# Last attention stage of a two-layer decoder: the negated row maxima move from VectorE to ScalarE

**Profiler page.** The page is one execution under the profiler, slowest core; times in us unless marked ns, Lnnn a source line. Parts: engine busy times, 40 slices in busy tenths (PEclk is TensorE's granted clock), DMA queues, the critical chain, the costliest instruction groups (busy, mean ns, idle before and its releaser), DMA issues. The chain is left out here.

```text
span 2594.1 us, 53062 instructions
## 1 busy us (share of the span) xinstructions
PE 1983.5 (76%) x17102; PEld 1512.1 (58%) x17103; DVE 1652.4 (64%) x5862; ACT 1440.9 (56%) x3660; POOL 578.8 (22%) x670
## 2 busy tenths in 40 slices
PE   4898898768999987999999956776776765077730
PEld 3555565465676766888888844554544544066530
DVE  1444444444776764666666639999999996456652
ACT  1777777515998973555555526666666661234320
POOL 1000000011100101111111102222222223773656
PEclk7999999857999997999999976666666665589975
DMA  4000000060000000000000000000000001565532
GB/s 93 6 5 4 5 5 4 3 259 25 18 10 10 10 18 7 2 0 0 0 0 0 0 11 5 5 5 4 5 4 5 3 0 35 160 210 183 181 116 60
DMA packets 92362, 95.53 MB, mean 37 GB/s; under 512 B 24338, under 2 KB 68546, under 8 KB 90178
## 3 DMA queue, kind: packets, MB, share of 16 engines
q1 hardware_dynamic: 74818, 60.31, 7.6%
q0 software_dynamic: 8192, 16.79, 2.2%
q10 hardware_dynamic: 9216, 16.78, 1.7%
HBM read 49.79 MB, written 44.06 MB: 36 GB/s over the span
## 5 line engine op out<-in xcount | busy, mean ns | idle before, releaser
L950 DVE TENSOR_TENSOR f_hidden_low<-f_hidden,f_hidden_high 128x512 f16<-128x512 f32 x256 | 184.4, 725 | 109.3 <-ACT f_hidden_high L1067 108.5
L1297 ACT ACTIVATE s_ex<-s_bank,s_nmx 128x128 f32<-128x128 f32 x512 | 145.9, 368 | 160.9 <-DVE s_nmx L1252 160.9
L1523 POOL TENSOR_TENSOR c_sc<-c_over,c_ex 128x512 f32<-128x512 bf16 x128 | 148.7, 1162 | 376.8 <-DVE c_over L1601 326.6
L1662 ACT ACTIVATE c_ex<-c_sc,c_nmx 128x128 f32<-128x128 f32 x512 | 163.6, 391 | 67.1 <-POOL c_sc L1523 42.9
L429 DVE TENSOR_REDUCE nmx<-bank 128x4 f32<-128x512 f32 x128 | 88.6, 692 | 155.0 <-PE bank L601 154.8
L1063 ACT ACTIVATE f_hidden<-f_up,f_b 128x512 f32<-128x512 f32 x256 | 174.8, 683 | 22.2 <-PE f_up L1020 22.0
L1191 POOL TENSOR_TENSOR s_rstd<-s_mom,s_neghalf 128x1 f32<-128x1 f32 x128 | 70.2, 548 | 490.6 <-DVE s_mom L179 490.6
L498 ACT ACTIVATE eh<-bank,nmx 128x128 f32<-128x128 f32 x512 | 147.2, 381 | 55.3 <-DVE nmx L429 55.3
L1032 PE MATMUL f_down<-f_w_high,f_hidden_high 128*128 128x128 f16 x1024 | 174.8, 219 | 1.5 <-DVE f_hidden_low L950 1.5
L1032 PE MATMUL f_down<-f_w_high,f_hidden_low 128*128 128x128 f16 x1024 | 174.8, 219 | 0.0
L1032 PE MATMUL f_down<-f_w_low,f_hidden_high 128*128 128x128 f16 x1024 | 174.8, 219 | 0.0
(11 more groups left out here) (375 smaller groups left out, 5701.5 us busy)
## 6 DMA issues: line engine op xcount, KB each, us to landing
slots_in<-r_zeros SPq DMA_DIRECT2D x16, 1024.0 KB
e_xg<-slots_in SPq DMA_DIRECT2D x64, 256.0 KB
slots_out<-e_yo ACTq DMA_DIRECT2D x64, 256.0 KB
f_w<-in_L_ffn_W SPq DMA_DIRECT2D x16, 256.0 KB, 3.0
e_staged<-in_L_ffn_keys SPq DMA_DIRECT2D x16, 256.0 KB, 3.6
e_staged<-in_L_ffn_values SPq DMA_DIRECT2D x16, 256.0 KB, 3.7
xres<-in_x SPq DMA_DIRECT2D x4, 512.0 KB, 6.3
cx<-in_ctx SPq DMA_DIRECT2D x32, 64.0 KB, 1.8
```

Source lines behind the costliest of these rows:

```text
L950: eng.tensor_tensor(hidden_parts[1][:, n % RING, c, :], hidden[:, n % RING, c, :], hidden_parts[0][:, n % RING, c, :], ALU.subtract).then_ ...
L1297: m = act.activation(ex[:, s, h * P:(h + 1) * P], bank[s][g % 2][:, h % HG * P:(h % HG + 1) * P], ACT.Exp, bias=nmx[:, s, h:h + 1])
L1523: pool.tensor_tensor(sc[:, s, g * 512:(g + 1) * 512].rearrange("p (h k) -> p h k", h=HG), over[:, s, :, :], ex[:, s, :].rearrange("p (h k) ...
L1662: m = act.activation(ex[:, s, h % HG * P:(h % HG + 1) * P], sc[:, s, h * P:(h + 1) * P], ACT.Exp, bias=nmx[:, s, h:h + 1])
```

**Timings so far.**

| what | before |
|---|---|
| time, median of 3 runs | 2590.89 us (2590.57 to 2598.68) |
| the profiled execution: time, span | 2595.95 us, 2594.1 us |
| VectorE busy over the span | 1652.4 us (64%) |
| ScalarE busy over the span | 1440.9 us (56%) |
| GpSimd busy over the span | 578.8 us (22%) |
| first and last start of the negation (128 of them) | 1557.2 us, 2135.5 us |

**Task.**

```python
q = (query @ Wq.T + bq).reshape(B, Q, H, hd).transpose(0, 2, 1, 3)   # H = 16, hd = 8
k = (key @ Wk.T + bk).reshape(B, K, H, hd).transpose(0, 2, 1, 3)
v = (value @ Wv.T + bv).reshape(B, K, H, hd).transpose(0, 2, 1, 3)
rel = jnp.einsum('bhqd,bhkd->bhqk', q, k) * scale
k_per_query = max(1, int(K * SPARSITY))                              # 12
top_rel = jax.lax.top_k(rel, k_per_query)[0]
threshold = top_rel[..., -1:]
attn = jnp.where(rel < threshold, -jnp.inf, rel)
attn = jax.nn.softmax(attn, axis=-1)
out = jnp.einsum('bhqk,bhkd->bhqd', attn, v)
...
return out @ Wo.T + bo
```

**Patch.** The negation of the maxima goes from VectorE's `rest_of_scores` to ScalarE's `exps`, where it waits for the maxima, and ScalarE then waits for its own result. VectorE has a semaphore increment in its place. The lengths that the timetable assumes for `rest` and `exps` change, and `exps` follows `top8` in it, not `rest`; so the fixed orders of the engines may differ too.

```diff
-                ("dve", ("rest", g), 0.95, [("dve", ("top8", g))] + ([("dve", ("next8", g - 1))] if g else [])),
-                ("act", ("exps", g), 1.15, [("dve", ("rest", g))] + ([("pool", ("keep", g - 1))] if g else [])),
+                ("dve", ("rest", g), 1.4, [("dve", ("top8", g))] + ([("dve", ("next8", g - 1))] if g else [])),
+                ("act", ("exps", g), 1.85, [("dve", ("top8", g))] + ([("pool", ("keep", g - 1))] if g else [])),
...
-            open_stages(dve, t.var, t.xn, t.low, t.top8, t.nmx, t.rest, t.next8, t.over, t.kept, t.ao)
+            open_stages(dve, t.var, t.xn, t.low, t.top8, t.rest, t.next8, t.over, t.kept, t.ao)
...
             def rest_of_scores(s, i, g):
 
                 dve.wait_ge(t.top8.sem[s], t.top8.at(i, g))
-                dve.tensor_scalar(nmx[:, s, g * HG:(g + 1) * HG], top[:, s, g * HG:(g + 1) * HG, 0], -1.0, None,
-                                  ALU.mult).then_inc(t.nmx.sem[s], 1)
+                dve.sem_inc(vgate, 1)
                 for h in range(g * HG, (g + 1) * HG):
...
-            open_stages(act, t.xt, t.c, t.qh, t.kh, t.qk, t.v, t.s, t.e, t.pt, t.o, t.aot)
+            open_stages(act, t.xt, t.c, t.qh, t.kh, t.qk, t.v, t.s, t.nmx, t.e, t.pt, t.o, t.aot)
...
             def exps(s, i, g):
 
+                act.wait_ge(t.top8.sem[s], t.top8.at(i, g))
+                act.mul(nmx[:, s, g * HG:(g + 1) * HG], top[:, s, g * HG:(g + 1) * HG, 0], -1.0
+                        ).then_inc(t.nmx.sem[s], 1)
                 act.wait_ge(t.kept.sem[s], t.kept.at(i, g - 1))
                 act.wait_ge(t.nmx.sem[s], t.nmx.at(i, g))
```

**Estimate beforehand.** The prediction took VectorE to bound the stage: 1.6 us less work a sequence, at most 51 us over 32, of which about 60%, some 31 us, would stay, giving 2560 us. The range was 2538 to 2598 us.

**Effect.** Change in run time: -1.3%.

The kernel after takes 2560.97 us (median of 4 runs, 2558.12 to 2563.15) against 2593.93 us for the kernel before beside it (the three runs above and a fourth, 2590.57 to 2598.68). The ratio is 0.9871, with a 95% interval of 0.9849 to 0.9893: about 33 us less. The profiled execution took 2563.15 us with a span of 2561.4 us.

What follows compares the result with a forecast made beforehand.

Steps and rivals of the forecast that it cites:

- VectorE bounds the stage: In each turn of 76.20 us VectorE is busy 70.05 to 70.55 us, ScalarE 50 to 52, TensorE 52 to 55.
- GpSimd's product held the negations up: VectorE's 0.85 us negations end with GpSimd's product; undisturbed ones take 0.17 us; stall about 1.27 us a sequence.
- the hold would not move to the replacement: Other VectorE operations beside GpSimd's product keep steady lengths, so the stall was not expected simply to move to the replacement.
- The sum of at most 51 us: VectorE loses 1.6 us of work a sequence, stall plus four times 0.08 us, at most 51 us over 32.
- about 60% of it stays: Of the 51 us taken off VectorE, about 60%, some 31 us, was counted on as kept in kernel time.
- a faster VectorE and the fixed order meet more waits: ScalarE's exponentials already wait 21.0 us of 304.8 for GpSimd's product; a faster VectorE meets these waits sooner.
- ScalarE's added operations have room: ScalarE gains four operations a sequence, at most 0.3 us each: 5 us a turn, with 24 us idle.
- the new order may place the waits worse: The engines' new fixed order may place the waits, such as ScalarE's for GpSimd's product, worse; no separate size given.
- The way to the other side: ScalarE, waiting for maxima, delays score copies; VectorE starves over half a microsecond more a sequence than saved: about 2607 us; slower: 0.14.

**Why the prediction was right.**

**The main cause.** The change took from VectorE, which bounds this stage, the negation, and most of what the negation took was not work: GpSimd's product held it up. Over 28 sequences VectorE's busy time fell from 475.79 to 434.47 us, 41.3 us, its idle time rose by 11.4, and the stretch became 29.9 us shorter; the kernel fell by 33 us, from 2593.93 to 2560.97, a ratio of 0.9871 (0.9849 to 0.9893). That much stayed because the same diff reordered the tasks: with the negation moved and all old orders kept, VectorE's busy time fell by 44.6 us, yet the kernel took 2577.11 us, 0.9951 of the kernel before. The new orders with the negation left on VectorE made the kernel slower, 2611.00 us or 1.0088.

**That VectorE bounds the stage** held. In the kernel after without any negation, with a constant bias in its place, ScalarE had 12.9 us less to do over those 28 sequences and VectorE the same 434.48 us; the kernel took 2561.27 us, 0.9897 of the time before (0.9870 to 0.9924), and so gained nothing.

**That GpSimd's product held the negations up** was read from one pair of rows, and the runs showed it. 60 of the 128 were held, 48 of them for 0.85 us and more, and each ended 0.02 to 0.03 us after a product. With nothing changed but the instruction, a negated reduction in place of a product with -1, all 128 took 0.174 to 0.188 us, 61 of them beside a product, and the kernel 0.9941 of the time before. The Trainium skill, page "SBUF — State Buffer", section "Who interferes with whom", says that VectorE's `tensor_scalar` can enter a mode that takes the port pair it shares with GpSimd, that the later of the two then waits out the other's whole instruction, and that `tensor_reduce` on trn2 never enters such a mode. Both traces agree with it: up to 1.16 us for the one form, 0.19 us at most for the other. That it is a port that holds the negation, no run here shows. The prediction's other half, that the hold would not move to the replacement, came true as well: its 512 operations in the kernel after took 0.270 to 0.280 us.

**The sum of at most 51 us** was nearly right. The whole stage's trace has 38.9 us of hold and, by the 0.08 us that an undisturbed negation costs, some 10 us more: 49. The 2 us too many come mostly from one number: a sequence does not take 19.05 us but 18.37 (514.28 us over 28), since the turns differ, and the 66 negations in 304.8 us belong to 16.5 sequences, not 16.

**That about 60% of it stays** was a guess with no row behind it. Measured over the 28 sequences it was 29.9 of 41.3, 72%; of the whole kernel it was 33 of the 49 us, 67%. That 2560 us was forecast and 2560.97 measured is luck in this: the sum was 2 us too large, the share too small, and the kernel before took 3 us more in the comparison than the time that the forecast started from. The reason given, that a faster VectorE and the fixed order meet more waits, was the right one: ScalarE's exponentials waited 63.1 us for GpSimd's product where it had been 34.8 and another 21.4 for VectorE's negation, and VectorE waited 18.6 us for the copies of the scores, 8.1 before. That ScalarE's added operations have room was right as well; they took 0.214 us each.

**The step that failed** is a side remark: that the new order may place the waits worse. It is the other way. The move with the old orders let VectorE's wait for the score copies grow to 33.8 us, against 18.6 with the new ones, and gained only 0.5%. The remark fits the new orders by themselves, which cost 0.9%, since 69 negations were then held and not 60. The prediction took the order for a risk on top of the move; in fact most of the gain came from the two together.

**The way to the other side**, ScalarE waiting in order for the maxima, holding the score copies up and so starving VectorE, did not come in the change. A kernel of about the time given for it, 2607 us, did turn up: with the negation moved, VectorE in the new order and ScalarE and TensorE in the old ones, VectorE waited 36.3 us for the scores and 23.0 us for the high parts (a 16-bit half of the projection that ScalarE writes), and the kernel took 2608.31 us. But the mechanism is another, as far as the trace shows: ScalarE waited 77.4 us there for GpSimd's product and 87.5 us for TensorE, and its list of waits has none for the maxima.

**What to carry to other kernels.**

When a small VectorE operation now and then lasts until a GpSimd operation beside it ends, suspect that it is being held and that its busy time is mostly waiting; here both another engine and another form of the instruction freed it. When the engine that bounds a hand-ordered pipeline becomes faster, read next which wait it runs into: here the move gained 0.5% with the old orders and 1.3% with orders remade for it on all engines. Test the move and the reordering apart and together, since neither's own result told what both would do.

**What was not expected of the hardware.**

A hold does not show as idle time: the 48 longest negations stand in the profile as 0.85 to 1.16 us of VectorE's busy time each. So VectorE looked busy for 92.5% of the stretch (475.79 of 514.28 us) when some 7% of the stretch was hold: the 112 negations in it took 54.9 us, 36 us more than 0.17 us each. And a reduction over 128x32 values took 0.174 to 0.188 us, about the 0.17 us of the undisturbed product over 128x4.
